# The first V weight loaded ahead of the first Q weight, V of pair 0 in exact arithmetic, fewer filler matmuls, and a gate in front of the weight stream

## The edit

The stream begins with V's first weight and then Q's. SyncE issues no weight until chunk 1 of x and K has landed. Both halves of pair 0's V are exact, one ahead of Q and one behind it, so that ScalarE's `high` and VectorE's `low` of this weight are gone. The filler matmuls go from 12 to 9 ahead of the first chunk and from 3 + 1 + 1 behind chunks 0, 1 and 2 to 3 behind chunk 1. Because the order is swapped, transfer number 8 (V of pair 2) now waits for the buffer of V of pair 0, which is released when V of pair 0 is done (`v_mm`), and no longer for the one of Q.

```diff
--- before.py
+++ after.py
@@ -48,7 +48,7 @@
 
 def stream_order():
 
-    by_turn = [[("q", 0), ("v", 0)]]
+    by_turn = [[("v", 0), ("q", 0)]]
     for p in range(PAIRS):
         now = [(m, p + 1) for m in "qkv"] if p + 1 < PAIRS else [("rows", j) for j in range(3)]
         if p == 1:
@@ -69,7 +69,7 @@
 
 def whole(k):
 
-    return k in (("q", 0), ("xq", 0), ("xq", 1), ("xk", 0), ("xk", 1))
+    return k in (("v", 0), ("q", 0), ("xq", 0), ("xq", 1), ("xk", 0), ("xk", 1))
 
 
 def high_engine(k):
@@ -345,6 +345,7 @@
 
             for c in range(DC):
                 sp.dma_start(first[:, c, :], first_in[c]).then_inc(chunk_in[c], 16)
+            sp.wait_ge(chunk_in[1], 16)
             for n, k in enumerate(ORDER):
                 if n == INDEX[("q", 2)]:
                     sp.dma_start(mask[:, :], mask_in).then_inc(mask_here, 16)
@@ -435,7 +436,6 @@
                 act.wait_ge(chunk_in[c], 16)
                 act.wait_ge(chunk_in[c + 1], 16)
                 nc.scalar.copy(xt4[:, 0, c:c + 2, :], x_f4[:, c:c + 2, :]).then_inc(x_hi, 1)
-            high(("v", 0))
             q_copy(0)
             for p in range(PAIRS):
                 mine = [k for k in BY_TURN[p + 1] if high_engine(k) == "act"]
@@ -607,7 +607,6 @@
                 dve.wait_ge(x_hi, c // 2 + 1)
                 nc.vector.tensor_tensor(xt4[:, 1, c:c + 2, :], x_f4[:, c:c + 2, :], xt4[:, 0, c:c + 2, :].bitcast(F32),
                                         ALU.subtract).then_inc(x_lo, 1)
-            low(("v", 0))
             for p in range(PAIRS):
                 mine = [k for k in BY_TURN[p + 1] if low_engine(k) == "dve"]
                 if p > 1:
@@ -893,29 +892,27 @@
                     for h in range(2):
                         nc.tensor.matmul(qk_bank[h][:, P:3 * P], first_k[:, c, h * P:(h + 1) * P], x_f4[:, c, :],
                                          start=c == 0, stop=c == DC - 1)
-                    if c == 0:
-                        keep_clock(3)
                     if c == 1:
                         pe.wait_ge(ident_set, 16)
                         residual(0)
                     if c > 0:
                         residual(c)
-                    if c in (1, 2):
-                        keep_clock(1)
+                    if c == 1:
+                        keep_clock(3)
+                def first_v(r):
+                    return exact(v0_bank[:, r * S:(r + 1) * S], lambda c: x_f4[:, c, r * P:(r + 1) * P],
+                                 lambda c: v_raw[:, c * S:(c + 1) * S], range(DC))
+
+                pe.wait_ge(*landing(("v", 0)))
+                first_v(0)
                 pe.wait_ge(*landing(("q", 0)))
                 exact(v_bank[:, 0:S], lambda c: x_f4[:, c, P:2 * P], lambda c: q_raw[:, c * S:(c + 1) * S],
                       range(DC)).then_inc(q_mm, 1)
-
-                pe.wait_ge(*landing(("v", 0)))
-                exact(v0_bank[:, 0:S], lambda c: x_f4[:, c, 0:P], lambda c: v_raw[:, c * S:(c + 1) * S], range(DC))
+                first_v(1).then_inc(v_mm, 1)
                 pe.wait_ge(q_out, 1)
                 transpose_q(0)
                 transpose_q(1)
                 pe.wait_ge(x_lo, 2)
-                pe.wait_ge(*low_count(("v", 0)))
-                slot = w_slot(("v", 0))
-                three(v0_bank[:, S:2 * S], lambda a, c: xt4[:, a, c, P:2 * P],
-                      lambda b, c: w_parts[b][:, slot, c * S:(c + 1) * S], range(DC)).then_inc(v_mm, 1)
                 q_project(1)
                 scores(0)
 
@@ -986,7 +983,7 @@
                 ins.then_inc(o_mm, 1)
 
             pe.wait_ge(zeros_set, 1)
-            keep_clock(12)
+            keep_clock(9)
             first_pair()
             for p in range(1, PAIRS):
                 if p > 1:
```

## What the kernel has to compute

```python
q = jnp.einsum('bsd,de->bse', hidden_states, wq).reshape(B, S, H, DQ)      # B 4, S 256, D 512, H 32
kv = jnp.einsum('bsd,de->bse', hidden_states, wkv)
k = kv[..., :H * DN].reshape(B, S, H, DN)
v = kv[..., H * DN:H * (DN + DV)].reshape(B, S, H, DV)
scores = jnp.einsum('bqhd,bkhd->bhqk', q[..., :DN], k) * scale
...
probs = jax.nn.softmax(scores, axis=-1)
attn = jnp.einsum('bhqk,bkhd->bqhd', probs, v).reshape(B, S, H * DV)
return jnp.einsum('bse,ed->bsd', attn, wo)
```

## Where the time went without the edit

| | before |
|---|---|
| median of 3 runs | 233.47 us (233.41 to 234.13) |
| the profiled execution, its own time | 233.39 us |
| span of the profiled core (slowest of 8) | 231.6 us |
| spans of the 8 cores | 230.2 to 231.6 us |
| TensorE busy | 222.7 us (96%) |
| VectorE, ScalarE busy | 164.1 us (71%), 142.1 us (61%) |
| DMA moved | 46.36 MB, mean 200 GB/s |

### Profiler output for the unedited kernel

How to read it: one execution, slowest core, us unless ns; L and a number is a source line. 1 busy time by engine, 2 the same in 40 slices (tenths; PEclk the granted TensorE clock), 3 DMA queues, 4 the chain that set the end, 5 groups by cost and what they waited for, 6 DMA issues and landing times.

```text
span 231.6 us, 4305 instructions; the slowest of 8 cores (230.2 to 231.6 us)
## 1 busy us (share of the span) xinstructions
PE 222.7 (96%) x1662; PEld 204.9 (88%) x1662; DVE 164.1 (71%) x344; ACT 142.1 (61%) x265; POOL 19.0 (8%) x16
## 2 busy tenths in 40 slices
PE   7999899999999999999999999999999999999980
PEld 3899799999999999999999999999998699988550
DVE  1269795958768595959586675949496587778744
ACT  3188795866767675858576667758585703563310
POOL 0000000041221404040100000000000100000300
PEclk9999999999999999999999999999999999999998
DMA  6999999769687969998787858586846252000001
GB/s 149 287 325 322 338 328 333 183 226 245 209 267 213 304 186 298 281 341 243 275 216 257 204 219 209 180 243 158 233 136 184 91 181 93 1 3 1 0 0 45
DMA packets 13700, 46.36 MB, mean 200 GB/s; under 512 B 1776, under 2 KB 2416, under 8 KB 13552
## 3 DMA queue, kind: packets, MB, share of 16 engines
q1 hardware_dynamic: 13392, 45.89, 65.2%
q10 hardware_dynamic: 288, 0.20, 0.3%
HBM read 45.82 MB, written 0.26 MB: 199 GB/s over the span
## 4 chain that ended last, share of the span: by engine, by line
PE 85%; DMA 5%; issue 5%; DVE 1%; POOL 1%; ACT 1%; POOLq 0%; DVEq 0%
PE bank L842 64%; PE bank L850 7%; DMA raw<-w_stream 5%; PE bank L856 3%; PE bank L1041 3%; PE bank L946 3%; PE bank L894 1%; PE bank L881 1%; PE bank L1071 1%; PE bank L983 1%; POOL raw L388 1%; ACT w_hi L397 0%; DVE raw L655 0%; PE bank L888 0%; POOLq L110 0%
## 5 line engine op out<-in xcount | busy, mean ns | idle before, releaser
L563 DVE TENSOR_TENSOR w_lo<-raw,w_hi 128x1024 fp32r<-128x1024 f32 (+1 forms) x69 | 82.4, 1213 | 6.2 <-ACT w_hi L397 4.7
L842 PE MATMUL bank<-w_hi,xt 128*128 128x256 f32 (+1 forms) x408 | 80.3, 287 | 1.0 <-ACT v L416 1.0
L397 ACT CAST w_hi<-raw 128x1024 fp32r<-128x1024 f32 (+1 forms) x69 | 70.6, 1050 | 4.6 <-DMA raw<-w_stream 4.5
L842 PEld LDWEIGHTS bank<-w_hi,xt 128*128 128x128 f32 x408 | 65.1, 189 | 1.6 <-issue 1.1
L842 PE MATMUL bank<-w_lo,xt 128*128 128x256 f32 (+1 forms) x204 | 57.7, 283 | 0.0
L842 PE MATMUL bank<-xt,w_hi 128*128 128x256 f32 x240 | 44.7, 284 | 0.0
L842 PEld LDWEIGHTS bank<-xt,w_hi 128*128 128x128 f32 x240 | 37.5, 188 | 1.3
L842 PEld LDWEIGHTS bank<-w_lo,xt 128*128 128x128 f32 x204 | 38.5, 189 | 0.2
L842 PE MATMUL bank<-xt,w_lo 128*128 128x256 f32 x120 | 33.6, 280 | 0.0
L592 DVE TENSOR_TENSOR at<-bank,at 128x256 fp32r<-128x256 f32 x15 | 6.4, 424 | 35.5 <-ACT at L424 35.5
L403 ACT ACTIVATE prob<-bank,small 128x256 f32<-128x256 f32 x32 | 14.9, 472 | 13.0 <-DVE small L573 13.0
(11 more groups left out here) (134 smaller groups left out, 274.7 us busy)
## 6 DMA issues: line engine op xcount, KB each, us to landing
raw<-w_stream SPq DMA_DIRECT2D x70, 512.0 KB, 7.0
raw<-ctx_cols SPq DMA_DIRECT2D x6, 512.0 KB, 7.6
raw<-ctx_rows SPq DMA_DIRECT2D x6, 512.0 KB, 5.7
rows<-ffn_rows SPq DMA_DIRECT2D x1, 1152.0 KB, 10.8
first<-first_in SPq DMA_DIRECT2D x4, 256.0 KB, 4.6
raw<-ctx_rows SPq DMA_DIRECT2D x1, 256.0 KB, 3.4
raw<-ctx_cols SPq DMA_DIRECT2D x1, 132.0 KB, 8.7
mask<-mask_in SPq DMA_DIRECT2D x1, 128.0 KB, 11.6
```

What stands on the lines that cost most here:

```text
L397: nc.scalar.copy(parts(k)[0], raw_of(k)).then_inc(hi_done["act"], 1)
L563: nc.vector.tensor_tensor(lo, raw_of(k), hi.bitcast(F32), ALU.subtract).then_inc(lo_done["dve"], 1)
L842: ins = nc.tensor.matmul(out_, lhs(a, st), rhs(b, st), start=start and k == 0, stop=stop and k == n - 1)
```

## A guess before measuring

The prediction took TensorE to bound the kernel almost everywhere, with the weight stream ending last in the early part; 0 for TensorE and +0.4 us for the stream gave 233.9 us, range 232.5 to 235.0 us.

## Measured

The edit cost 0.53% of the run time.

| | before | with the change |
|---|---|---|
| median | 233.5 us | 234.7 us |
| ratio to before | | 1.0053, 95% interval 1.0037 to 1.0069 |
| mean span of all cores over all compared executions | 231.14 us | 231.91 us |

The change made the kernel slower by half a per cent, 1.2 us. The mean span is the average over the 8 cores of every execution, with a standard error of 0.03 to 0.04 us here; the time follows the slowest core and so moves a little more. The mean span of before was taken in a later session than its median. The experiments were timed in two later sessions, in which the median of before was 234.0 us and its mean span 231.14 and 231.17 us; every ratio is to before in its own session.

The account below looks back on a forecast made before the run.

Parts of the forecast that it names:

- a loss of 0.4 us in the weight stream: Start of stream: weights issued from about 5 us, not 2.58 us; chunks 2 and 3 fill most, 0.4 us lost.
- Three fillers at 0.37 us and two at 0.22 us are worth 1.5 us: TensorE's early work: three of the first twelve fillers and two later ones go, shortening it by 1.5 us.
- Float32 costs 0.5 us more than the split form: One half of V on TensorE: 1.95 us by float32 against 1.42 us for twelve split matmuls, 0.5 us back.
- The stream ends last, and the gate costs it 0.4 us: Early part: the weight stream, not TensorE's work, ends last; issuing weights only after chunk 1 adds 0.4 us.
- The wait of 1.0 us: TensorE's only wait inside the attention loop, at 26.4 us, after V of pair 2's weight lands at 25.70 us.
- the later issue of this weight: V of pair 2, issued some 2 us later but behind several transfers anyway: counted as nothing.
- TensorE's gain only lengthens a wait: About 1.0 us saved early on TensorE only lengthens its existing 1.0 us wait at 26.4 us: 0 for TensorE.

## Review

### Why the prediction was right in its range and wrong in its account

The prediction was 233.9 us in a range of 232.5 to 235.0 us, with "within 0.3%" as the likeliest case at 0.37 and "slower" at 0.34. The kernel took 234.7 us, ratio 1.0053 (1.0037 to 1.0069): it was slower. That the number lay in the range is luck in good part: a loss of 0.4 us in the weight stream, which didn't happen, stood in for a loss of another kind that the prediction didn't have.

**The main cause was not in the prediction.** It is the order of TensorE's work: before, it did Q, V's first half, the two transposes of Q and V's second half; now it does V's first half, Q, V's second half and the transposes. With V in float32 and nothing else changed the kernel took 1.0004 times the time of before (0.9983 to 1.0025); with the new order put on top of that, and nothing more, 1.0034 times (1.0015 to 1.0053), and the mean span of the cores rose from 231.33 to 232.33 us. From the other side, the change with the order taken back had a mean span 0.61 us lower than the whole change (231.30 against 231.91 us). What the order does is in the chain of waits: from the end of Q on, ScalarE copies Q (0.37 us), makes the high part of the next weight (0.95 us), and VectorE makes the low part (1.24 us), together 2.6 us, with the gaps 2.75 us. In the old order TensorE had 1.73 us of V's first half, 0.22 us of transposes and about 1.4 us of V's second half to cover that, 3.35 us; in the new one V's first half is done before Q, only one half of V, 1.73 us, and the transposes are left, 1.95 us, and 2.75 - 1.95 is the wait of 0.8 us on every core. The prediction counted the durations of what TensorE does and didn't ask what each of them covers. By this sum it is V's first half, now ahead of Q, that is missing at Q of pair 1. The second half, now ahead of the transposes, is missing one step later: when ScalarE made the high part of that weight ahead of Q's copy, the wait went on to K of pair 1 (0.84 to 1.00 us on seven cores; ratio 1.0047), where ScalarE's two copies, the high part and the low part follow the transposes for 3.1 us. So it isn't one badly placed instruction. What either half's place costs by itself was not measured. V's weight coming first in the stream was not run apart either; in the float32 kernel with the new order, though, the weights of Q of both pairs had landed before they were needed on seven of the eight cores, and the wait of 0.81 us is on all eight.

The traces add up to the same. In the mean of the cores (the one with the late weight left out) TensorE starts its first Q or V matmul 0.5 us earlier with the change, but takes 8.9 us from there to K of pair 1 where before took 7.7 us; the difference, 0.7 to 0.8 us, is what the mean span rose by (0.77 us).

**"Three fillers at 0.37 us and two at 0.22 us are worth 1.5 us" was mis-sized.** The mean over twelve mixed two speeds: on the profiled core the first eight gaps between fillers are 0.40 to 0.43 us and the last three 0.29, 0.22 and 0.22 us, and it is the last ones that go. Alone, the new fillers let TensorE's first K matmul start 0.57 us earlier in the mean of the cores (4.87 against 5.44 us) and gave 0.13 us of mean span (ratio 0.9990, 0.9965 to 1.0016), because Q's weight lands in the mean at 10.2 to 10.4 us and TensorE now comes before it.

**"Float32 costs 0.5 us more than the split form" was too high.** Twelve split matmuls take 1.4 us and the float32 half takes 1.73 us, not the 1.95 us that the sum took from one line of the chain of waits: 0.3 us more. The kernel with that change alone had a mean span only 0.19 us higher. ScalarE and VectorE are free of one weight; that this is what gave the rest back was not isolated.

**"The stream ends last, and the gate costs it 0.4 us" was wrong.** The wait of 1.0 us that this rested on was the profiled core's own: of the other seven cores, one waited 0.4 us at that place and six not at all. With the change no core waits there; on the seven cores without a late weight V of pair 2 lands at 22.9 to 25.0 us, before it was 23.9 to 25.7 us, though it is issued about 3 us later. With the gate taken out of the change the mean span was 231.85 us instead of 231.91 us. The prediction was right that the later issue of this weight would cost nothing.

**"TensorE's gain only lengthens a wait" had the right form.** Almost nothing of the shorter early work reached the end, but it was the first weights and not V of pair 2 that took it: in the run with the fillers alone six cores waited 0.2 to 1.3 us for the stream at the first Q or V matmul.

In mean spans the single effects on before are -0.13 us (fillers) and +0.19 us (float32), then +1.00 us (order, on float32), and the whole is +0.77 us. The parts don't add: the 0.3 us between them is more than the standard errors of 0.03 to 0.06 us. The order cost 1.00 us on the kernel with the old fillers and no gate, and 0.61 us on the one with the new fillers and the gate; on that one some cores already lost time in the old order, three of them 0.57 to 1.08 us at Q of pair 1 and two 1.0 and 1.4 us at the first weights. That this is the difference is likely, not shown.

The time of the slowest core rose by 1.2 us, 0.4 us beyond the mean span. Part of that may be no effect at all: in the two later sessions the kernel before measured 234.0 us and not 233.5 us, and 234.7 us is 0.7 us over that. How much is due to weights that land late on single cores stays open: the kernels with the gate had the larger distance between the slowest core and the mean (1.2 to 1.5 us, against 0.8 to 1.2 us), but no pair of runs shows it outside its interval in the time.

### What to carry to other kernels

Before moving a piece of work on the engine that bounds the kernel, ask what the piece covers: add up what the other engines must do between the two ends of it, and see what work is left in its place. Each half of V, 1.4 to 1.7 us of TensorE's work that looked free to move, was part of the cover for 2.6 to 3.1 us of copying and splitting. Look at a wait on all cores before a forecast rests on it, and price a piece that is taken out by its own duration at its place, not by the mean of its group.

### What the runs showed of the hardware that was not expected

TensorE's fillers (512 columns) start 0.43 us apart at first and 0.22 us apart later, the two levels of its clock, 1.2 and 2.4 GHz, although the profile's windows give a granted clock of 1.00 for this stretch; here the level is read from the spacing alone. The Trainium skill ("TensorE: Matmul & The Clock Gate", Part 1, the section "Wait — 56ns, not 53.3ns?") gives 426.7 ns from start to start at 1.2 GHz and 215.7 ns at 2.4 GHz for this size; the trace agrees. The moment of the step differs from core to core and run to run. On core 5 of the kernel before with V in float32, the last six of the twelve fillers took 1.48 us in the old order and 2.56 us in the new one, with the same twelve fillers ahead of everything else, and the first Q or V matmul came at 10.84 and 12.08 us. Among the eight cores of the kernel before, the first K matmul starts between 5.10 and 5.87 us. That moves one core's start by up to 1.2 us, and a comparison of two single traces would put it down to the change.

A long wait in this stretch can cost twice. On core 3 of the profiled execution of the changed kernel Q's weight landed at 15.0 us and TensorE stood for 2.9 us; then its clock fell. The windows of 1 us of that core (window, us, busy time of each engine, granted clock, DMA share, GB/s):

```profile
14.00:15.00 1.00, 0.00 (x0) 0.00 (x0) 0.00 (x0) 0.00 (x0) 0.00 (x0) 0.97 1.13 411
15.00:16.00 1.00, 0.93 (x2) 0.84 (x3) 0.00 (x0) 0.00 (x0) 0.00 (x0) 0.50 1.08 258
...
18.00:19.00 1.00, 1.00 (x5) 0.83 (x5) 0.00 (x0) 0.29 (x2) 0.00 (x0) 0.82 1.07 369
```

For three microseconds it ran at 0.50: the sixteen matmuls behind the wait took 5.33 us, where they took 3.72 us on core 1, and the core's span was 236.0 us against 230.6 to 232.5 us for the seven others. With the new fillers alone on the kernel before, one core waited 2.2 us for a weight that landed late, ran at 0.50 soon after, and had a span of 234.2 us where the others had 230.4 to 232.6 us. The shorter waits for a weight on other cores of these two executions, up to 1.3 us, left the granted clock at 1.00.
